# Attention output normalised by VectorE in 32 by 32 blocks instead of through TensorE transposes

### What is the reference?

```python
x = x + attn(cond(x, cond_8, ...), Wq, bq, Wk, bk, Wv, bv, Wf, bf)
x = x + ffn(cond2(x, cond_8, ...), U1, V1, b1, U2, V2, b2)

def attn(x, ...):                      # x: (8, 256, 128), 16 heads of 8
    scores = einsum('bhqd,bhkd->bhqk', q, k) / sqrt(8) + bias
    a = softmax(scores, axis=-1)
    out = einsum('bhqk,bhkd->bhqd', a, v)
    return out.transpose(0, 2, 1, 3).reshape(B, S, D) @ Wf + bf
```

### What was edited?

VectorE turns the PV bank itself in 32 by 32 blocks into `OT`, divides there, and turns the quotient back in 32 by 32 blocks into `OnT`. The host orders the rows of `wf` to match. `turn_o`, `turn_on` and ScalarE's `take_o` and `take_ont` go, as does the identity matrix. The normalisation stands on VectorE after the maxima of the unit at u == 1, the projection on TensorE after PV's first part at u == 3; the projection of sample 4 moves from the late part into the steady one, and low-rank work of the late part moves forward.

```diff
     if _m < S_LAST:
         S_ORDER.append(("S", _m + LEAD))
         if _u == 3 and _i >= 1:
-            S_ORDER.append(("turn", _i - 1))
-        if _u == 2 and _i >= 2:
-            S_ORDER.append(("out", _i - 2))
+            S_ORDER.append(("out", _i - 1))
...
-            def take_o(i):
-                act.wait_ge(pv_done, UNITS * (i + 1))
-                wait(act, on_done, i)
-                nc.scalar.activation(OS[:, :], O_ps, ACT.Copy).then_inc(o_taken, 1)
-            def take_ont(i):
...
-                nc.scalar.activation(OnT[:, :], T_ps[n % 3][:, 0:SEQ], ACT.Copy).then_inc(ont_taken, 1)
...
+            def normalise(i):
+                dve.wait_ge(pv_done, UNITS * (i + 1))
+                nc.vector.transpose(OT[:, :].rearrange("p (q h u) -> p h q u", h=2, u=32),
+                                    O_ps.rearrange("p (h q u) -> p h q u", h=2, u=32)).then_inc(o_taken, 1)
+                dve.wait_ge(o_taken, i + 1)
+                src = OT[:, :].rearrange("p (n u) -> p n u", u=32)
+                nc.vector.reciprocal(rden[:, :].rearrange("p (n c) -> p n c", c=2), src[:, :, 16:32:HD])\
+                    .then_inc(rden_done, 1)
                 dve.wait_ge(rden_done, i + 1)
...
+                    On[:, :].rearrange("p (n c d) -> p n c d", c=2, d=HD),
+                    src[:, :, 0:16].rearrange("p n (c d) -> p n c d", c=2),
...
                     ALU.mult).then_inc(on_done, 1)
+                dve.wait_ge(on_done, i + 1)
+                nc.vector.transpose(OnT[:, :], On[:, :]).then_inc(ont_done, 1)
...
                 if m < S_LAST:
                     reduce_unit(m + LEAD)
...
+                if u == 1 and i >= 1:
+                    normalise(i - 1)
+                if u == 3 and 1 <= i < 6:
+                    dve.wait_ge(s_done, S_AT["out", i - 1] + 1)
+                    residual(i - 1, s_bank(("out", i - 1))[:, 0:SEQ])
...
-                        turn_o(i - 1, s_bank(("turn", i - 1))[:, 0:512]).then_inc(s_done, 1)
...
-                        out_project(i - 2, s_bank(("out", i - 2))[:, 0:SEQ]).then_inc(s_done, 1)
+                if u == 3 and 1 <= i < 6:
+                    s_free(("out", i - 1))
+                    out_project(i - 1, s_bank(("out", i - 1))[:, 0:SEQ]).then_inc(s_done, 1)
...
-                    turn_on(i - 2, T_ps[T_AT[x] % 3]).then_inc(t_done, 1)
...
             pv(7, 2)
-            t_read(T_ORDER[T_LAST2])
-            turn_on(6, T_ps[2]).then_inc(last_on, 1)
             pv(7, 3)
             pv(7, 4)
-            out_project(6, late(("out", 6))[:, 0:SEQ]).then_inc(late_done, 1)
             ff_up(0, 2)
             ff_up(0, 3)
-            turn_o(7, late(("turn", 7))).then_inc(late_done, 1)
             ff_up(1, 0)
             ff_up(1, 1)
-            pe.wait_ge(ont_taken, 7)
-            turn_on(7, T_ps[2]).then_inc(last_on, 1)
+            out_project(7, late(("out", 7))[:, 0:SEQ]).then_inc(late_done, 1)
...
-    wf = g["L0_attn_Wf"].reshape(2, 2, 4, HD, D).swapaxes(1, 2).reshape(D, D)
+    wf = g["L0_attn_Wf"].reshape(2, 2, 2, 2, HD, D).transpose(2, 3, 0, 1, 4, 5).reshape(D, D)
```

More of the change, by code:

```diff
@@ L28, in _columns @@
     return out, at
-A_COLS, A_TOTAL = _columns(("wq", 128), ("wk", 128), ("wv", 128), ("wf", 128), ("ident", 128), ("bv", NB * 64),
+A_COLS, A_TOTAL = _columns(("wq", 128), ("wk", 128), ("wv", 128), ("wf", 128), ("bv", NB * 64),
                            ("bq", 1), ("bk", 1), ("bf", 1), ("signs", HP))
@@ L72 @@
         T_ORDER.append(("max", _i + 1))
-    if _u == 0 and _i >= 2:
-        T_ORDER.append(("on", _i - 2))
 S_AT = {x: n for n, x in enumerate(S_ORDER)}
@@ L77 @@
 S_EARLY = LEAD + 1
-L_ORDER = [("out", 4), ("P", 0), ("turn", 5), ("P", 1), ("out", 5), ("turn", 6), ("P", 2), ("out", 6), ("turn", 7),
-           ("out", 7), ("P", 3)]
+L_ORDER = [("P", 0), ("P", 1), ("out", 5), ("P", 2), ("out", 6), ("out", 7), ("P", 3)]
 L_AT = {x: n for n, x in enumerate(L_ORDER)}
-T_LAST2 = max(n for n in range(len(T_ORDER)) if n % 3 == 2)
 def diagonal_last(side, h):
@@ L151, in adaln_attention_ffn @@
         PB = [[sb(f"PB{k}{a}", [128, 512]) for a in range(2)] for k in range(UNITS)]
-        OS = sb("OS", [128, 2 * SEQ])
+        OT = sb("OT", [128, 2 * SEQ])
         rden = sb("rden", [128, 2 * NT * HALF])
-        On = sb("On", [128, NT, D])
+        On = sb("On", [128, SEQ])
         OnT = sb("OnT", [128, SEQ])
@@ L220, in adaln_attention_ffn @@
             sem, ("max_signed", "max_hi", "max_split", "mrow0_done", "mrow_done"))
-        rden_done, on_done, ont_taken, x1_done = map(sem, ("rden_done", "on_done", "ont_taken", "x1_done"))
-        late_done, last_on = map(sem, ("late_done", "last_on"))
+        rden_done, on_done, ont_done, x1_done = map(sem, ("rden_done", "on_done", "ont_done", "x1_done"))
+        late_done = sem("late_done")
         p_taken, h_done, gelu_done, q_done, q_taken, y_done, y_taken = map(
@@ L424, in take_max @@
                 nc.scalar.activation(mrow[b % 2][:, :], T_ps[n % 3][0:4 * HP, 0:SEQ], ACT.Copy).then_inc(mrow_done, 1)
-            def take_o(i):
-                act.wait_ge(pv_done, UNITS * (i + 1))
-                wait(act, on_done, i)
-                nc.scalar.activation(OS[:, :], O_ps, ACT.Copy).then_inc(o_taken, 1)
-            def take_ont(i):
-                n = T_AT["on", i]
-                act.wait_ge(t_done, n + 1)
-                wait(act, x1_done, i)
-                nc.scalar.activation(OnT[:, :], T_ps[n % 3][:, 0:SEQ], ACT.Copy).then_inc(ont_taken, 1)
             def gelu(u, f):
@@ L447, in _ @@
                 exp_unit(m)
-                if u == 1 and i >= 1:
-                    take_o(i - 1)
                 if u == 2 and i + 1 < B:
                     take_max(i + 1)
-                if u == 0 and i >= 2:
-                    take_ont(i - 2)
             act.wait_ge(pb_done, 1)
             nc.scalar.activation(warm[:, :], pbias[:, :], ACT.Gelu_apprx_tanh)
[L457 to L463, removed]
             for u in range(PAIRS):
@@ L466, in _ @@
                     gelu(u, f)
-                if u == 0:
-                    last_ont(B - 1)
         @block.vector
@@ L540, in take_first_max @@
                 nc.vector.tensor_copy(mrow[0][:, :], s_bank(("max", 0))[0:4 * HP, 0:SEQ]).then_inc(mrow0_done, 1)
[L542 to L546, removed]
+            def normalise(i):
[6 more added lines that the diff above has]
+                    .then_inc(rden_done, 1)
                 dve.wait_ge(rden_done, i + 1)
-                wait(dve, ont_taken, i)
                 nc.vector.tensor_tensor(
-                    On[:, :, :].rearrange("p t (n a d) -> p (t n) a d", a=2, d=HD),
-                    src[:, :, 0:16].rearrange("p n (a d) -> p n a d", a=2),
-                    rden[:, :].rearrange("p (n a o) -> p n a o", a=2, o=1).broadcast_to([128, 2 * NT * 4, 2, HD]),
+                    On[:, :].rearrange("p (n c d) -> p n c d", c=2, d=HD),
+                    src[:, :, 0:16].rearrange("p n (c d) -> p n c d", c=2),
+                    rden[:, :].rearrange("p (n c o) -> p n c o", c=2, o=1).broadcast_to([128, 2 * NT * 4, 2, HD]),
                     ALU.mult).then_inc(on_done, 1)
+                dve.wait_ge(on_done, i + 1)
+                nc.vector.transpose(OnT[:, :], On[:, :]).then_inc(ont_done, 1)
             def residual(i, ps):
@@ L592, in _ @@
                     reduce_unit(m + LEAD)
[L593 to L600, removed]
+                if u == 1 and i >= 1:
[3 more added lines that the diff above has]
+                    residual(i - 1, s_bank(("out", i - 1))[:, 0:SEQ])
+                if m == S_LAST + 1:
                     take_p(0)
                 elif m == S_LAST + 2:
-                    normalise(5, late(("turn", 5)))
+                    take_p(1)
+                    residual(5, late(("out", 5))[:, 0:SEQ])
                 elif m == S_LAST + 3:
-                    take_p(1)
-                elif m == S_LAST + 6:
-                    residual(5, late(("out", 5))[:, 0:SEQ])
+                    take_p(2)
                 elif m == S_LAST + 7:
-                    normalise(6, late(("turn", 6)))
-                elif m == S_LAST + 8:
-                    take_p(2)
+                    residual(6, late(("out", 6))[:, 0:SEQ])
             def take_q(u):
@@ L625, in finish @@
                     .then_inc(y_taken, 1)
-            residual(6, late(("out", 6))[:, 0:SEQ])
-            normalise(7, late(("turn", 7)))
+            normalise(7)
+            residual(7, late(("out", 7))[:, 0:SEQ])
+            take_p(3)
             take_q(0)
-            residual(7, late(("out", 7))[:, 0:SEQ])
             finish(0)
-            take_p(3)
             for u in range(1, PAIRS):
@@ L714, in s_free @@
                     pe.wait_ge(mrow0_done, 1)
-                elif kind == "turn":
-                    pe.wait_ge(on_done, of + 1)
                 else:
@@ L735, in t_read @@
                     pe.wait_ge(t_taken, of + 1)
-                elif kind == "max":
```

(50 more changed lines are left out.)

### What did one profiled run look like?

One profiled execution on the slowest core, in us unless ns is written; L12 is line 12 of the kernel. 1 busy time (PEld: TensorE's weight loads), 2 busy tenths in 40 slices (PEclk: granted clock), 3 DMA queues, 4 the chain that ended last, 5 costly groups with the idle time before them and its releaser, 6 DMA issues.

```text
span 161.8 us, 5166 instructions
## 1 busy us (share of the span) xinstructions
PE 145.7 (90%) x2188; PEld 89.8 (55%) x2188; DVE 89.7 (55%) x154; ACT 91.6 (57%) x175; POOL 40.5 (25%) x77
## 2 busy tenths in 40 slices
PE   6989999898968889999899898998999999999870
PEld 2457887565745557666466475565676555423110
DVE  0064746779686877676775667665734131325341
ACT  3046566551941786947557376567486676774500
POOL 8962667615537530202002010020020000000000
PEclk9999999999999999999999999999999999999997
DMA  3999666975500003407025043000000000001111
GB/s 107 310 312 301 245 163 224 212 179 153 132 0 10 0 8 82 122 17 175 20 61 138 8 109 90 8 0 6 6 0 10 4 0 4 0 0 65 65 65 65
DMA packets 15350, 14.06 MB, mean 87 GB/s; under 512 B 1248, under 2 KB 13024, under 8 KB 15200
## 3 DMA queue, kind: packets, MB, share of 16 engines
q1 hardware_dynamic: 14896, 12.75, 28.2%
q10 hardware_dynamic: 432, 0.99, 1.8%
HBM read 6.26 MB, written 1.05 MB: 45 GB/s over the span
## 4 chain that ended last, share of the span: by engine, by line
PE 75%; DVE 13%; DMA 3%; POOL 2%; issue 2%; ACT 2%; SPq 0%; POOLq 0%
PE bank L851 11%; PE pair L758 11%; PE pair L748 7%; PE bank L758 5%; DVE mx L524 5%; PE pair L645 5%; PE bank L664 4%; DVE mx L533 3%; PE pair L936 3%; PE bank L957 3%; PE bank L673 3%; PE bank L679 3%; PE bank L947 3%; PE bank L655 2%; PE bank L748 2%; PE pair L890 2%
## 5 line engine op out<-in xcount | busy, mean ns | idle before, releaser
L418 ACT ACTIVATE PB<-bank 128x512 f32<-128x512 f32 x80 | 44.6, 597 | 22.4 <-PE bank L758 22.2
L758 PE MATMUL pair<-stack 62*64 62x64 bf16 (+3 forms) x512 | 29.4, 237 | 0.0
L758 PE MATMUL bank<-stack 64*64 64x64 bf16 (+3 forms) x512 | 29.4, 237 | 0.0
L748 PE MATMUL pair<-cb 64*128 64x128 bf16 (+1 forms) x96 | 18.4, 242 | 7.6 <-DVE mx L535 3.2
L851 PE MATMUL bank<-PB,vaug 128*32 128x64 f32 (+3 forms) x512 | 24.0, 305 | 0.0
L528 DVE TENSOR_REDUCE mx<-pair 128x4 f32<-128x1024 f32 x16 | 19.6, 1223 | 6.6 <-PE pair L758 6.6
L758 PEld LDWEIGHTS pair<-stack 62*64 62x64 bf16 x512 | 16.4, 105 | 7.8
L533 DVE TENSOR_REDUCE mx<-pair 128x4 f32<-128x768 f32 x16 | 15.3, 956 | 8.6 <-PE pair L758 8.6
L748 PE MATMUL bank<-cb 64*128 64x128 bf16 (+1 forms) x96 | 18.8, 242 | 0.1
L758 PEld LDWEIGHTS bank<-stack 64*64 64x64 bf16 x512 | 16.2, 105 | 0.9
L325 POOL TENSOR_TENSOR mt<-mx,pa 128x64 f32<-128x64 f32 x8 | 2.5, 315 | 55.5 <-DVE mx L535 55.4
(11 more groups left out here) (87 smaller groups left out, 219.1 us busy)
## 6 DMA issues: line engine op xcount, KB each, us to landing
stack<-parts SPq DMA_DIRECT2D x48, 128.0 KB, 2.9
wexp<-in_wexp_dram SPq DMA_DIRECT2D x7, 386.5 KB, 5.4
out_dram<-Y SPq DMA_DIRECT2D x4, 256.0 KB, 2.5
xT<-in_xT_dram ACTq DMA_DIRECT2D x2, 256.0 KB, 4.3
stack<-in_qc_dram SPq DMA_DIRECT2D x4, 128.0 KB, 3.4
stack<-in_kc_dram SPq DMA_DIRECT2D x4, 128.0 KB, 3.4
xT<-in_xT_dram SPq DMA_DIRECT2D x1, 512.0 KB, 6.3
pf<-in_pf_dram SPq DMA_DIRECT2D x1, 455.0 KB, 5.6
```

The lines of the kernel that those rows point to most:

```text
L418: nc.scalar.activation(PB[kind][1 - k][:, :], T_ps[n % 3], ACT.Exp).then_inc(t_taken, 1)
L748: nc.tensor.matmul(out, C("twice", rows), tri.rearrange("p (n s) -> p n s", n=1).broadcast_to([64, 2 * blocks, 64]), start=(n == 0), stop= ...
L758: return nc.tensor.matmul(ps[64 * c:64 * c + 64, at:at + 64 * w], s[rows, head, x, 64 * block:64 * block + 64], s[rows, head, 1 - x, seen] ...
```

### What were the times without the change?

| what | before |
|---|---|
| median of three runs | 163.81 us |
| the profiled execution's own time | 163.6 us |
| its span in the trace | 161.8 us |
| TensorE (PE) busy | 145.7 us, 90% |
| ScalarE (ACT) busy | 91.6 us, 57% |
| VectorE (DVE) busy | 89.7 us, 55% |
| granted clock of TensorE | 0.994 |
| share of the chain that ended last | PE 75%, DVE 13%, DMA 3% |
| one sample in the steady stretch (from L533 at 88.14 to L533 at 99.28 us) | 11.14 us |
| row maxima of one unit on DVE: L528; L533 and L535; L524 twice | 1.22; 1.37; 1.37 us |
| residual on DVE, L557 | 0.48 us |

### What happened to the run time?

New time over old: 0.961, so faster.

The changed kernel took 157.49 us (157.32 to 157.85, four runs) against 163.81 us before: a ratio of 0.961, with a 95% interval of 0.958 to 0.964. The profiled execution's span fell from 161.8 to 155.5 us. In some executions of several kernels TensorE's granted clock was lowered for a while and the time is higher; the comparisons leave out those in which that cost more than about 1.5%.

The account below looks back on a forecast made before the run. TensorE, 90% busy, was taken to bound the kernel: 163.8 - 7.7 (turns removed) + 2.8 (longer waits for VectorE) = 158.9 us, with the likeliest put at 159.3 us; range 157.3 to 162.6 us.

Parts of the forecast that it names:

- TensorE is rid of 0.96 us of the chain for each sample, 7.7 us in all: TensorE, all eight samples: two sets of turns, 0.59 and 0.37 us of the chain, leave; 7.7 us gained.
- VectorE's line is about 6.0 us and lengthens TensorE's wait by 0.55 us: VectorE, first unit's scores to bank free for fourth: about 6.0 us; TensorE waits some 1.4 us instead of 0.84.
- Five steady samples: Samples where TensorE would wait about 0.55 us more each for VectorE: 2.8 us given back.
- In the late part the whole gain stays: Late part, no maxima left: VectorE has room, so the 0.96 us a sample is kept whole.
- seldom on the chain: ScalarE: it loses two copies that seldom lay on the chain; no gain was given for them.
- The last sample's normalisation has nothing but feed-forward work to hide behind: End of kernel: reason for putting the likeliest time at 159.3 us, a little above the sum of 158.9 us.
- the 0.4 us that I had put on top of the sum: Last sample's normalisation: likeliest time set at 159.3 us where the terms summed to 158.9 us.
- The way to a slower kernel: VectorE: block turns at twice the copy's cost add 1.1 us a sample, 6.4 us in all, about 165.3 us; slower 0.09.

### Why was the prediction right, and where its sum was off?

The prediction was 159.3 us in a range of 157.3 to 162.6; measured were 157.49 us. The direction held, and so did the view that TensorE's work bounds the kernel and that VectorE's longer line gives something back. Two terms were off. VectorE's wait was put far too high. The work taken off TensorE came out near the forecast, but in part for a reason that the prediction did not have; so it is in part luck that the forecast came within 1.8 us.

**The main cause.** The time fell because TensorE lost the turns of each sample together with the slot that the first turn held among the banks, while VectorE's added work made TensorE wait only 0.06 us longer. In a steady sample TensorE has 0.96 us less to do (the turns' 0.59 and 0.37 us), and it waits no longer than before although VectorE does about 1 us more: 0.90 against 0.84 us. The sample falls from 11.14 to 10.23 us. With six turns put back in five samples where TensorE never waits, a sample took 0.81 us more and the kernel 161.66 us; put back where it waits for VectorE, they cost 0.2 us in all. With the first turn cut to a quarter in the old kernel, and its place among the banks kept, the time did not move (163.63 us): the wait behind it grew from 0.29 to 0.62 us. And with that place put back in the new kernel without any work in it, TensorE went on 0.63 us later in a sample, at full clock. So the first turn's work did not count in the steady samples; what it did cost was its slot between the two pair banks, which made TensorE wait for the maxima of the unit just made. The two traces split the 0.91 us of a sample: from the start of one unit's maxima to TensorE's scores behind its last wait, where the first turn and its slot had stood, 6.13 us became 5.60, and the rest, where TensorE never waits and the second turn had stood, went from 5.00 to 4.64. The 0.36 us there is the second turn's work (0.37 us), which therefore counted directly; it was not cut by itself. The 0.53 us is near the 0.63 us of the slot, which was tested in the new order only.

**"TensorE is rid of 0.96 us of the chain for each sample, 7.7 us in all": near in sum, not in kind.** I took the first turn's 0.59 us from a place in the late part, where it does stand on the chain. In the steady samples it stood ahead of a wait. The whole chain of the kernel before holds the second turn's 0.37 us seven times and the first turn's 0.59 us three times, all three in the late part: 4.4 us, not 7.7. Most of the rest came all the same, because the first turn's slot went with it, of which the prediction said nothing. That the one made up for the other was luck.

**"VectorE's line is about 6.0 us and lengthens TensorE's wait by 0.55 us": the term that was mis-sized.** The wait grew by 0.06 us, so a full sample gained 0.91 us where the forecast had 0.96 - 0.55 = 0.41. Over three such samples that is 1.5 of the 1.8 us between forecast and measurement. The line measured 5.60 us. The block turns were priced well (0.71 and 0.45 us for an estimated 0.70 and 0.38). The maxima were not: I added their mean durations, 1.22 us and 1.37 us for each of two units, but neighbouring instructions on VectorE overlap in the trace, and from start to start the three units take 1.14, 1.17 and 1.20 us; TensorE goes on 0.14 us after that. The arithmetic added to it: these durations and the 1.95 us sum to 5.9 us and not 6.0, and 6.0 less TensorE's 4.7 us is a wait of 1.3 us and not 1.4. TensorE's own work beside the line is 4.7 us, as forecast. The line itself does count: with the first block turn made twice a sample took 0.60 us more.

**"Five steady samples": one of them lost.** The first grew from 9.89 to 10.23 us, because a projection and VectorE's block turns are now in it: TensorE's work fell only from 9.60 to 9.33 us, its waits grew from 0.29 to 0.90 us. The forecast had it gain 0.41 us like the others. This works against the gain and is in part made good in the late part, from which sample 4's projection left.

**"In the late part the whole gain stays": near in size, with two new waits.** After the last maxima 3.2 us were gained (3.1 to 6.3). From TensorE had gone both turns of three samples, 3 x 0.96 = 2.9 us, sample 4's second turn, 0.37 us, and one projection of 0.63 us, 3.9 us in all; 0.59 and 0.25 us came back as waits that the kernel before did not have:

```profile
127.16 0.23 PE L712 MATMUL bank<-cb 64*128 64x128 bf16 x1 [0.59 <-ACT PB L411]
...
134.82 0.67 PE L822 MATMUL pair<-OnT,pa 128*128 128x256 f32 x2 [0.25 <-DVE OnT L527]
```

ScalarE's copies, which I had called seldom on the chain, stand on the chain of the kernel before nowhere. Put back into the changed kernel in all samples, they cost nothing in the steady ones and 0.8 us behind them; what their leaving gave in the old order is not shown by that. The shares of turns, copies and moved low-rank work in these 3.2 us were not separated further.

**"The last sample's normalisation has nothing but feed-forward work to hide behind":** that work was nearly enough; TensorE waited 0.25 us ahead of the last projection, and the 0.4 us that I had put on top of the sum was not needed.

**The way to a slower kernel** was a block turn at twice the price of a copy. It was excluded by the 0.71 us measured; with the first turn doubled, 0.60 of the added 0.71 us came through in a sample, so such a price would indeed have shown almost whole.

### What carries over to other kernels?

Before counting the work that an engine is rid of, look at what stands behind it: work in front of a wait can be free, and cutting it then only lengthens the wait, while the buffer slot that it occupies may be what makes the wait. When work moves to an engine that others wait for, measure that engine's line from start to start between the two waits, not as a sum of mean durations. A 32 by 32 block turn on VectorE was a good trade here, and is worth a try where the data lie in groups of 32 rows and the constant matrix behind it can be reordered on the host, so that no full transpose is needed.

### What was not expected of the hardware?

TensorE's granted clock fell more often in kernels whose waits were a little longer. In the changed kernel it waits 0.40 and 0.50 us in a sample, 0.7 us of work apart, and the clock stays at 1.00 (2.4 GHz) throughout the profiled execution (0.993 to 0.997 on average in the other three). With the block turn made twice the waits are 1.0 and 0.5 us, and in one of five samples the clock stood at 0.50 (1.2 GHz) from 105 to 108 us; that sample took 1.4 us more. With an empty bank slot put in they are 0.40 and 0.99 us with one short matmul between them, and the clock fell after them in the samples that followed: 0.72, 0.95 and 0.58 on average in three stretches of 6.0 to 7.4 us, and the kernel took up to 170.5 us. The Trainium skill, TensorE: Matmul & The Clock Gate, Part 1: The HAM clock gate, describes two levels, of which the lower is the default and the higher is released by activity; the two levels in these rows agree.

That the waits cause the falls is not shown. The clock also fell without a change in them: three of fourteen executions of the kernel before on one chip took 169.2 us at a mean clock of 0.959, and with six turns put back ahead of a sample's first unit the profile shows 0.50 from 52 to 54 us, before the steady samples. On the chip of the empty slot the kernel before took 163.6 to 163.8 us in seven of seven executions, the one with the first turn cut 171.7 and 171.8 us in two of four, and the one with the empty slot 165.6 us or more in three of four. So a kernel with slightly longer waits can lose more than the waits themselves; why the clock falls stays open.
